# An expert's weights loaded by SyncE at a row taken from a register, in place of a GpSimd gather

**Profiler page.** One profiled execution on the slowest core, in us unless ns is written; L12 is line 12 of the kernel. 1 busy time (PEld: TensorE's weight loads), 2 busy tenths in 40 slices (PEclk: granted clock), 3 DMA queues, 4 the chain that ended last, 5 costly groups with the idle time before them and its releaser, 6 DMA issues.

```text
span 12259.0 us, 263925 instructions
## 1 busy us (share of the span) xinstructions
PE 9865.3 (80%) x52099; PEld 7158.7 (58%) x52099; DVE 9259.5 (76%) x45115; ACT 7308.5 (60%) x23169; POOL 9081.4 (74%) x8651
## 2 busy tenths in 40 slices
PE   6878888888788888887888878887888888887887
PEld 5556555555565555555555556555555555555555
DVE  5777777777777777777777777777777777777776
ACT  4656566565565565665656656566666565665565
POOL 3777777777777777777777777777777777777776
PEclk8999899898998998999999989899999999999898
DMA  5444444444444444444444444444444444444443
GB/s 160 112 112 109 110 106 113 106 114 107 111 110 111 106 111 108 113 108 111 107 111 108 110 108 110 109 109 110 110 110 112 109 110 109 112 109 112 107 110 94
DMA packets 1333278, 1355.75 MB, mean 111 GB/s; under 512 B 277592, under 2 KB 1157180, under 8 KB 1296636
## 3 DMA queue, kind: packets, MB, share of 16 engines
q1 hardware_dynamic: 1053836, 777.94, 25.1%
q0 software_dynamic: 277744, 558.79, 18.7%
HBM read 1249.56 MB, written 86.13 MB: 109 GB/s over the span
## 4 chain that ended last, share of the span: by engine, by line
DVE 35%; PE 34%; issue 14%; DVEq 8%; POOL 4%; ACT 3%; DMA 2%; ACTq 0%; SPq 0%; POOLq 0%
PE dense_ps L1366 12%; DVE tile_store L1038 5%; DVE onehot L975 4%; DVE onehot L978 4%; PE pair_ps L1353 4%; PE kv_ps L1389 4%; POOL rows L494 3%; PE pair_ps L1355 3%; DVE tile_store L1033 3%; DVE bars L897 2%; DVE pairs L941 2%; PE turn_ps L1411 2%; DVEq L974 2%; DMA tile_store<-z_dram 1%; DVE pos L924 1%
## 5 line engine op out<-in xcount | busy, mean ns | idle before, releaser
L494 POOL DMA_INDIRECT rows<-folded_dram,row_index x8192 | 8619.4, 1052 | 2905.7 <-issue 2767.7
L1366 PE MATMUL dense_ps<-pair_weight,table 128*128 128x256 f32 x16384 | 4665.8, 411 | 2.0 <-ACT pair_weight L686 2.0
L1366 PEld LDWEIGHTS dense_ps<-pair_weight,table 128*128 128x128 f32 x16384 | 3056.7, 208 | 398.0 <-issue 12.4
L686 ACT ACTIVATE pair_weight<-pair_ps 128x512 f32<-128x512 f32 x4096 | 2444.7, 597 | 1264.8 <-PE pair_ps L1355 1107.2
L706 ACT ACTIVATE rows<-rows,weight 128x128 f32<-128x128 f32 x8192 | 2812.9, 395 | 93.4 <-DMA rows<-folded_dram,row_index 82.9
L1353 PE MATMUL pair_ps<-bars,barred 128*128 128x512 bf16 x4096 | 1699.3, 415 | 332.6 <-DVE bars L897 292.6
L1355 PE MATMUL pair_ps<-tile_store,sel 96*128 96x256 bf16 x8192 | 1712.9, 293 | 0.0
L897 DVE TENSOR_TENSOR bars<-rankB,countB 128x1024 bf16<-128x1024 bf16 x2048 | 1404.4, 686 | 44.2 <-issue 10.1
L1355 PEld LDWEIGHTS pair_ps<-tile_store,sel 96*128 96x128 bf16 x8192 | 859.8, 105 | 672.2 <-issue 169.3
L1420 PE MATMUL turn_ps<-C,b_probs 128*128 128x128 f32 x1024 | 328.9, 321 | 1036.3 <-ACT b_probs L728 1016.6
L1389 PE MATMUL kv_ps<-C,rows 128*128 128x128 f32 x8192 | 1066.6, 273 | 0.0
(11 more groups left out here) (203 smaller groups left out, 14598.8 us busy)
## 6 DMA issues: line engine op xcount, KB each, us to landing
tile_store<-z_dram SPq DMA_DIRECT2D x512, 512.0 KB
tile_store<-piece_dram SPq DMA_DIRECT2D x2048, 96.0 KB
rows<-folded_dram,row_index POOLq DMA_INDIRECT x8192
rankB<-code_dram SPq DMA_DIRECT2D x2048, 64.0 KB
countB<-code_dram SPq DMA_DIRECT2D x2048, 32.0 KB
piece_dram<-pieces SPq DMA_DIRECT2D x256, 192.0 KB
rows<-in_tables_t SPq DMA_DIRECT2D x16, 1024.0 KB, 6.1
code_dram<-code SPq DMA_DIRECT2D x256, 64.0 KB
```

Source lines behind the costliest of these rows:

```text
L494: return nc.gpsimd.indirect_dma_start(out=dst, out_offset=None, in_=table, in_offset=bass.IndirectOffsetOnAxis(ap=index, axis=0))
L686: nc.scalar.activation(pair_weight[:, k % 2, :], pair_ps[k % 2][:, :], ACT.Exp).then_inc(pair_weight_ready, 1)
L1366: last = mm(dense_ps[:, 0:COLS], table[:, d, 2 * k + jh, :], pair_weight[:, k % 2, COLS * jh:COLS * (jh + 1)], start=(k == 0 and jh == 0), ...
```

**Timings so far.**

| what | value |
|---|---|
| time, median of 3 runs | 12241.06 us (12235.96 to 12251.04) |
| profiled execution, its own time | 12260.88 us |
| profiled execution, span | 12259.0 us |
| TensorE busy | 9865.3 us (80%) |
| VectorE busy | 9259.5 us (76%) |
| GpSimd busy | 9081.4 us (74%), 8651 instructions |
| ScalarE busy | 7308.5 us (60%) |
| chain that ended last | VectorE 35%, TensorE 34%, issue 14%, VectorE's sequencer 8%, GpSimd 4%, ScalarE 3%, DMA 2% |

**Reference program.**

```python
h = tok(x)                                   # sum of three embedding rows per token
h = h + attn0(layernorm(h))
# ffn0: route_id has 64 entries, one for each 128 * 128 / 64 tokens (two sequences)
a = relu(flat @ Wi.T + bi)
for l in range(2):
    shared = a @ Ws[l] + bs[l]
    routed = where(route == e, a @ Wr[l, e].T + br[l, e], 0), summed over the experts e
    a = relu(shared + routed + a)
h = h + (a @ Wo.T + bo)
h = h + attn1(layernorm(h))
h = h + product_key_attention(layernorm(h))  # top 16 of 64 x 64 keys, 8 heads, rows gathered
```

**Patch.** The expert's row number goes into a one-partition line `route_line`, one entry for each group. SyncE reads the group's entry into a register and starts a plain transfer of 128 consecutive rows at that offset, after the transfers of the second dense head. For group 0 it does so in the setup, once the table is stored. GpSimd no longer gathers the expert, and it no longer waits for the previous group's feed-forward net.

```diff
+        route_line = sb("route_line", [1, ROUTES + 1], I32)
...
+            def expert(g):
+                if valid(g):
+                    if some(g):
+                        sp.wait_ge(ffn_ps_ready, g)
+                        hold(sp, g)
+                    line = sp.value_load(route_line[0:1, bass.ds(g, 1)], min_val=0, max_val=EXPERTS * 128)
+                    sp.dma_start(expert_w[:, :], expert_table[bass.ds(line, 128), :]).then_inc(expert_arrived, 16)
...
             sp.dma_start(expert_table.rearrange("(e p) c -> p e c", p=128), experts).then_inc(experts_stored, 16)
+            sp.wait_ge(experts_stored, 16)
+            sp.wait_ge(cur_ready, 1)
+            expert(0)
...
                     if valid(i + 1):
                         code_transfers(i + 1, d)
+                    if d == 1:
+                        expert(i + 3)
 
             iterations(sp, body)
+            sp.wait_ge(expert_arrived, 16 * (GROUPS + 1))
...
                     pool.wait_ge(emb_used, g)
                     hold(pool, g)
-                    pool.wait_ge(ffn_ps_ready, g)
-                    hold(pool, g)
                 for s in range(PAIR):
                     for n, table in enumerate((emb2, emb3, emb4)):
                         gather(emb[:, s, n, :], table, index_cur[:, s, n:n + 1]).then_inc(emb_loaded, 16)
-                gather(expert_w[:, :], expert_table, index_cur[:, 0, 3:4]).then_inc(expert_arrived, 16)
...
-            pool.wait_ge(expert_arrived, 16 * GROUPS)
...
-            v.tensor_scalar(index_all[:, 0:SEQS, 3].rearrange("p (g s) -> p g s", s=PAIR),
-                            route_f.unsqueeze(2).broadcast_to([128, ROUTES, PAIR]),
-                            C[:, C_PART:C_PART + 1], None, ALU.add)
+            v.memset(route_line[:, :], 0)
+            dve.drain()
+            v.tensor_copy(route_line[:, 0:ROUTES], route_f[0:1, :])
```

**Estimate beforehand.** The prediction took VectorE, TensorE and ScalarE handing work to each other as the bound, not GpSimd. About 1.3 us plus 2.5 to 3.8 us saved in the fill, about 4 to 5 us, gave 12,236 us, between 12,200 and 12,258.

**Effect.** Run time stayed within half a per cent, up by 0.26%.

The changed kernel takes 12,271.61 us (median of 7), the kernel before 12,241.06 us (median of 7): ratio 1.0026, 95% interval 1.0014 to 1.0037. It is slower by about 30 us, where a gain of 5 us was forecast. Executions of one and the same kernel spread by some 50 us (12,221.29 to 12,274.51 in 35 of the kernel before), so differences of this size need many of them.

A forecast was written before the change was run, and what follows sets the result against it.

The forecast's parts named there:

- What it adds lies on SyncE.: On SyncE's queue: the change adds only a wait, a register read and one issue per group, which should fit.
- GpSimd is full but not the limit: GpSimd, steady state: nearly always busy because it runs ahead; ScalarE waited for its rows 0.9 us in 9,000 us.
- The rival that GpSimd's lateness matters unseen: GpSimd's gathers: lateness matters through timing the waits don't show, all 80 us return; faster by over 0.2% got 0.20.
- The freed time becomes a longer stop at the ring of buffers: GpSimd's queue, steady state: nearly all of about 80 us saved becomes a longer stop at the ring of four buffers.
- SyncE has room for a register read and one more issue: SyncE after the second head's transfers: a few us should fit, as it waits some 15 us a piece for ranks.
- The rival that SyncE's queue loses 1 us a group: SyncE's read or load delays the next head's rank transfer; 64 us on the chain, 12,305 us; slower got 0.09.
- The start gains 4 to 5 us: Pipeline fill: about 1.3 us off the first group's chain, plus two or three expert gathers, 2.5 to 3.8 us.
- The range: Whole kernel: predicted time between 12,200 and 12,258 us, around 12,236 us.
- the 9% for slower: Whole kernel: chance 0.09 of being slower, against 0.71 for within 0.2% and 0.20 for faster by over 0.2%.
- the terms in the sum: Pipeline fill: about 1.3 us in the first group and 2.5 to 3.8 us of gathers, together about 4 to 5 us.

**Why the prediction was wrong.**

The prediction was 12,236 us, 5 us under the kernel before; 12,271.61 us were measured, 30 us above it. The main cause is not the expert's way into the chip but two more instructions in VectorE's setup, which move VectorE's whole loop two places on in its instruction stream. A kernel that is the one before plus a clear and a drain in that setup, and nothing else, took 12,258.80 us, ratio 1.0019 (1.0007 to 1.0031). The changed kernel with VectorE's instructions and the buffers put back to those of before, but with the load still on SyncE and no gather, took 12,235.96 us, ratio 0.9996 (0.9985 to 1.0006).

- **"What it adds lies on SyncE."** This is the step that failed. The list of what the change adds left out VectorE's setup, a term put at nothing without a reason: some lines of the diff that run once and cost well under a microsecond there (the clear 0.11 us, the copy 0.18 us). Two more instructions there, alone, gave the ratio of 1.0019 above. With them, three stops of 0.28 to 0.45 us in each iteration moved to other instructions, and iterations over 190 us went from 13 to 25 of 58 in the profiled executions. At about 3.7 us each the 12 more are 44 us; less the iterations of 189 to 190 us that they partly replaced, the 58 iterations together took 34.7 us more.
- **GpSimd is full but not the limit.** Right. With 1.26 us a group less on GpSimd, and the load on SyncE, the time did not change by more than the noise (ratio 0.9996, 0.9985 to 1.0006, with VectorE as before). The freed time became waiting: GpSimd waited 1.6 us more an iteration in that kernel. The rival that GpSimd's lateness matters unseen, so that all 80 us of its gathers come back, is outside the interval, which reaches down to a gain of 18 us.
- **The freed time becomes a longer stop at the ring of buffers that takes the gathered rows.** The place was partly off: the wait that grew in the profile is for VectorE's row numbers, 355.6 us in 9,000 us in the changed kernel against 43.4 us before.
- **SyncE has room for a register read and one more issue.** Right: the kernel before with that load added took 12,244.91 us, ratio 1.0001 (0.9991 to 1.0010). The rival that SyncE's queue loses 1 us a group, 64 us in all, is ruled out by the upper end of the interval, 12 us for the whole kernel.
- **The start gains 4 to 5 us**, 1.3 us in the first group and the rest from two or three gathers less while the pipeline fills. Only the first part shows: with the gathered expert's transfer off the chain that ended last, the products behind it on TensorE began at 57.12 instead of 58.63 us, 1.5 us earlier. By the fourth group the gain is 5.2 us, but that point also came at 547.5 us, 4.0 us early, in a kernel whose setup does what it did before and only has its buffers moved. With VectorE as before, the interval of the whole change, about 18 us down to 7 us up, holds both the forecast gain and none.
- **The range** of 12,200 to 12,258 us and the 9% for slower were set by the terms in the sum. An effect of this size, from instructions that run once, was in neither.

What stays open: how two places in the stream make iterations long, and which of the moved stops does it, if it is the stops. The listed stops did not grow in sum. Added up over the tiles that carry them, `rank_code`, `xn`, `negbest`, `best` and `top` before and `selected`, `best` and `rstd` after, they went from 67.2 to 62.8 us in 9,000 us, so their length does not make the loss; that their place does is argued. Long iterations mostly go with a start of TensorE some 0.2 us earlier and with more time at 1.2 GHz. That the moved stops make this shift is argued from the counts (6 to 14 of 58 in the four kernels with VectorE's loop as before, 21 to 25 in the three with it two places later), and not from a run that moves one stop alone. A kernel whose loop is one instruction shorter, so that its stops lie elsewhere again, came between (ratio 1.0009, 0.9999 to 1.0019, 19 of 58 over 190 us); it also left out the expert loads, so it does not decide.

**What to carry to other kernels.**

Count an edit to setup code that runs once as a possible change to every loop behind it on that engine: compare the engine's small unexplained stops before and after, by instruction, before explaining a difference of a few tenths of a per cent by the work that was moved. When a kernel holds a small loss and a change of instruction count, add the instruction count alone to the kernel before; here that took one clear and one drain. Here, taking an engine's work away brought nothing clear of the noise: it was full, but its reader had waited for it 0.9 us in 9,000 us.

**What the runs showed of the hardware.**

VectorE's stops stand at fixed places of its stream. All of its instructions in an iteration of the kernel before were counted in the trace, the sequencer's included, from `index_cur` as number 0. Stops of 0.28 to 0.45 us on average stand before number 102, 615 and 743, and smaller ones, of 0.15 to 0.17 us, before 358 and 999. In the changed kernel they stand before 100, 612 and 741. In the kernel whose loop is one instruction shorter, stops of 0.22 to 0.45 us stand before 103, 231, 487, 615, 743 and 999: 128 apart or twice that. The Trainium skill, page "Runtime: NRT & Kernel Launch", section "Instruction fetch mechanics", says that an engine's instruction memory is refilled in blocks of 256 instructions and that crossing a block is mostly hidden. The traces agree with neither as it stands: stops lie 128 apart (103 and 231, 615 and 743), and up to 0.45 us show, in each of 48 iterations. That the stops are such refills no run here shows. A much longer stop, 3.5 us on average (168.2 us in 48), stands before `index_cur`, where an iteration begins; it did not move with the others.

The iterations of this kernel do not stretch evenly: most take about 187.6 us or about 191.3 us, with few between. Four products on TensorE that take 1.03 us at 2.4 GHz take 1.92 us at 1.2 GHz, and the same idle stretch of 3.33 us was followed by a longer or a shorter time at the lower level. In the kernel after, 19 of the 23 iterations in which TensorE started again early, less than 31.70 us after the iteration's beginning, were long, and 6 of the other 35. So a shift of some 0.2 us goes together with 3.7 us in one iteration and with nothing in the next; that it causes them is not shown.
